# A four-layer graph network on one core: counts returned in pieces, a turned sum, queries normalised with nodes on partitions, differences and tables made in parts

### Which function is being tuned?

```python
# layer 0: attention over edges, sums by dst
q, k, v = (x @ W + b).reshape(N, 4, 16); nq, nk, npos = l2norm(q), l2norm(k), l2norm(pos_enc)
attn = einsum('phd,phd->ph', nq[dst], nk[src // 125] + npos[src % 125])
out0 = segment_sum(attn[..., None] * v[src // 125], dst).reshape(N, 64) @ Wo + bo
x = layernorm(x + out0 + x)
# layer 1: softmax over each dst, of leaky_relu(xl[src] + xr[dst] + edge_attr @ We.T) . att
out1 = relu(layernorm(segment_sum(alpha * xl[src], dst) + bias + x) * gamma + beta)
x = layernorm(x + out1)
# layer 2: a mean over edges of a small network
m = relu(concat(x[src], x[dst]) @ W1 + b1) @ W2 + b2
x = layernorm(x + segment_sum(m, dst) / max(count(dst), 1))
# layer 3: a mean of neighbours
x = layernorm(x + (segment_sum(x[src], dst) / max(count(dst), 1)) @ w_neigh.T + x @ w_self.T + b_self)
```

### What was edited?

1. The transposed x and the queries are made early in the set-up, nodes on partitions; their norms are one number for each node and head, and the normalised queries are turned afterwards. PSUM is cleared by matmuls with zeros in place of a memset.
2. The first two differences of counts are taken in four parts each, two parts ahead of the first matmul, the others between the first products.
3. The tables of layers 1 and 2 are copied and split by PSUM bank, with ScalarE taking a share. Layer 2's clearing and nearest rows no longer wait for the split, and its first ids are brought before layer 1's second pass.
4. Six eighths of the matrix return in 96 pieces of 128 KB, one beside each of the first 96 steps of layer 2; the store's layout is partition first. The last two eighths return behind x3.
5. Layer 2's sum is kept turned (features on partitions), and the transposes behind it are gone. Layer 3's own-row projection is put before its sums and the neighbour projection between them.
6. Some passes of the norms' inputs are merged or moved ahead of waits.

```diff
+HALF = NB * AB // 2
+PIECE = HALF // (NIX * GS)
+NPIECE = (NAB - 2) * 2 * NIX * GS
...
-        adj_dram = nc.dram_tensor("adjacency", (NAB, P, NB * AB), F32, kind="Internal").ap()
+        adj_dram = nc.dram_tensor("adjacency", (P, NAB, NB * AB), F32, kind="Internal").ap()
...
+            def batches(body, after, beside=None, turns=0):
+
...
+                            if also:
+                                also(t, u * GS + s)
...
+                turn(0, after[0], beside)
+                if beside:
+                    with sp.Fori(1, turns) as t:
+                        turn(t, after[0], beside)
+                with sp.Fori(max(turns, 1), NQ // (NIX * GS) - 1) as t:
                     turn(t, after[0])
                 turn(NQ // (NIX * GS) - 1, after[1])
...
+            for k in range(4):
+                wait_next("a_made")
+                load(a_dram.rearrange("(b p) c -> p b c", p=P)[:, k * NB // 4:(k + 1) * NB // 4, :],
+                     split(rows[:, k * 512:(k + 1) * 512], HID), "a_out")
+            sp.wait_ge(S("a_out"), 64)
             sp.wait_ge(S("tables_made"), 2)
-            for k in reversed(range(2, NAB)):
-                load(adj[:, k * NB * AB:(k + 1) * NB * AB], adj_dram[k], "adj_in")
+            adj_halves = adj[:, 0:NB * N].rearrange("p (m c) -> p m c", c=HALF)
+            kept_halves = adj_dram.rearrange("p k (f c) -> p (k f) c", c=HALF)
+
+            def reload(t, j):
+                here = slice(j * PIECE, (j + 1) * PIECE)
+                load(adj_halves[:, bass.ds(t + 4, 1), here].rearrange("p o c -> p (o c)"),
+                     kept_halves[:, bass.ds(t + 4, 1), here].rearrange("p o c -> p (o c)"), "adj_in")
             batches(lambda q, s, i: landed("l2", s, i),
-                    (lambda t, u: indices("l2", u, NIX * (t + 1) + u), lambda t, u: None))
-            done(sp, "l2_near_ps", NQ)
-            sp.wait_ge(S("agg_made"), 1)
-            for k in reversed(range(2)):
-                load(adj[:, k * NB * AB:(k + 1) * NB * AB], adj_dram[k], "adj_in0")
+                    (lambda t, u: indices("l2", u, NIX * (t + 1) + u), lambda t, u: None), reload, 2 * (NAB - 2))
...
             load(x3_dram.rearrange("(b p) c -> p b c", p=P), x[:, :, :], "x3_out")
             sp.wait_ge(S("x3_out"), 16)
             load(x3t[0:KVOL, :, :], x3_dram[0:NB * KVOL, :].rearrange("(i r) c -> r i c", r=KVOL), "x3t_in")
             load(x3t[KVOL:P, :, :], x3_dram[NB * KVOL:N, :].rearrange("(r i) c -> r i c", r=LEFT), "x3t_in")
+            done(sp, "l2_near_ps", NQ)
+            wait_next("aggT_half")
+            for k in reversed(range(2)):
+                load(adj[:, k * NB * AB:(k + 1) * NB * AB], adj_dram[:, k, :], "adj_in0")
...
 
+            wait_next("ident")
+            pe.wait_ge(S("x_in"), 16)
+            for b in range(NB):
+                last = pe.transpose(flat[0:C, 1024 + b * P:1024 + (b + 1) * P], x[:, b, :], ident[:, :])
+                if b % 4 == 3:
+                    last.then_inc(S("xT_ps"), 1)
+            pe.wait_ge(S("q_in"), 16 * NQW)
+            for b in range(NB):
+                if b % 4 == 0:
+                    wait_next("xT_made")
+                last = pe.matmul(flat[:, 1024 + b * P:1024 + (b + 1) * P], xT[:, b * P:(b + 1) * P], wq[:, :], start=True,
+                                 stop=True, skip_group_check=True)
+                if b % 4 == 3:
+                    last.then_inc(S("q_ps"), 1)
+            pe.matmul(ps[0:NI, 7, 0:2 * C], xT[:, 0:NI], wkv[0:C + 1, :], start=True, stop=True).then_inc(S("kv_ps"), 1)
+
...
             for made, at_, table in (("dstB_ps", 3072, dst_f), ("srcB_ps", 0, src_f)):
...
-            transpose_nodes(lambda b: x[:, b, :], C, "xT_ps")
...
-            for k in range(4):
-                wait_next("xT_made")
-                pe.matmul(ps[:, k, :], wq[:, :], xT[:, k * 512:(k + 1) * 512], start=True, stop=True) \
-                    .then_inc(S("qT_ps"), 1)
-            pe.matmul(ps[0:NI, 4, 0:2 * C], xT[:, 0:NI], wkv[0:C + 1, :], start=True, stop=True) \
-                .then_inc(S("kv_ps"), 1)
...
-            for k in range(4):
-                wait_next("sqT_made")
-                last = pe.matmul(ps[:, 4 + k, :], headmask[:, :], sqT[:, k * 512:(k + 1) * 512], start=True, stop=True)
-            last.then_inc(S("ss_ps"), 1)
...
+            wait_next("wt_made")
+            wait_next("stage_made")
+            for b in range(NB):
+                last = pe.transpose(acc[:, b * P:(b + 1) * P], qn[:, b * P:(b + 1) * P], ident[:, :])
+                if b % 4 == 3:
+                    last.then_inc(S("q_ps"), 1)
+            pe.wait_ge(S("q_taken"), 8)
+            wait_next("stage_made")
+            for k in range(8):
+                last = pe.matmul(ps[:, k, :], zeros[0:1, 0:P], zeros[0:1, :], start=True, stop=True,
+                                 skip_group_check=True)
+            last.then_inc(S("ps_zero"), 1)
...
-                done(pe, "adj_diff", NAB - 1 - max(2 * quarter, 1))
+                if n:
+                    done(pe, "adj_diff", NAB - 1 - max(2 * quarter, 1))
                 for p in range(PAIRS + 1):
                     m = n * (PAIRS + 1) + p
+                    if n == 0 and p < PAIRS and p % 2 == 0:
+                        done(pe, "first_diff", p // 2)
+                    if n == 0 and p == PAIRS:
+                        done(pe, "adj_diff", 1)
                     weigh(m, n, p, quarter)
                     if m:
...
+            project(lambda b: acc[:, b * P:(b + 1) * P], xT[0:C, :], w1a[:, :], P, ready="xT_made", bank_done="bank_ps")
+            project(lambda b: top[:, b * P:(b + 1) * P], xT, w1b[:, :], P, bank_done="bank_ps")
+            pe.wait_ge(S("a_made"), 4)
...
+            pe.wait_ge(S("bank_made"), 8)
+            wait_next("stage_made")
...
-                    last = pe.matmul(acc[:, bass.ds(known[s][j // DUO], HID)], oh[s % SLOTS][:, j, :], pay[s % SLOTS][:, j, :],
+                    last = pe.matmul(acc[:, bass.ds(known[s][j // DUO], P)], pay[s % SLOTS][:, j, :], oh[s % SLOTS][:, j, :],
...
-            wait_next("agg_made")
-            transpose_nodes(lambda b: rows2[:, b * P:(b + 1) * P], HID, "aggT_ps")
-            project(lambda b: acc[:, b * C:(b + 1) * C], aggT2, w2[:, :], C, "proj_ps", "aggT_made")
+            for b in range(NB):
+                if b % 8 == 0:
+                    wait_next("aggT_made")
+                if b % 8 == 4:
+                    wait_next("aggT_half")
+                last = pe.matmul(top[:, b * C:(b + 1) * C], aggT2[:, b * P:(b + 1) * P], w2[:, :], start=True, stop=True,
+                                 skip_group_check=True)
...
+            for b in range(NB):
+                if b % 4 == 0:
+                    done(pe, "xT_made_l3", b // 4)
+                last = pe.matmul(acc[:, b * C:(b + 1) * C], xT[:, b * P:(b + 1) * P], wns[:, C:2 * C], start=True,
+                                 stop=True, skip_group_check=True)
+            last.then_inc(S("self_ps"), 1)
+
+            def neighbours(n, quarter):
                 done(pe, "l3_aggT", n)
                 for b in range(4 * quarter, 4 * quarter + 4):
                     last = pe.matmul(acc[:, NB * C + b * C:NB * C + (b + 1) * C], aggT2[0:C, b * P:(b + 1) * P],
                                      wns[0:C, 0:C], start=True, stop=True, skip_group_check=True)
-            last.then_inc(S("proj_ps"), 1)
+                last.then_inc(S("self_ps"), 1)
+
+            order3 = (1, 2, 3, 0)
+            pe.wait_ge(S("x3t_in"), 32)
+            for n, quarter in enumerate(order3):
+                if quarter:
+                    pe.wait_ge(S("adj_in"), 16 * NPIECE)
+                else:
+                    pe.wait_ge(S("adj_in0"), 32)
+                for i in range(NB):
+                    last = pe.matmul(ps[0:C, 4 + quarter, :], x3t[:, i, :], adjB[:, 2 * quarter:2 * quarter + 2, i, :],
+                                     start=i == 0, stop=i == NB - 1, skip_group_check=True)
+                    if n and i == 3:
+                        neighbours(n - 1, order3[n - 1])
+                last.then_inc(S("l3_sum"), 1)
+            neighbours(3, order3[3])
...
+                wait_next("xT_ps")
+                act.activation(xT[0:C, k * 512:(k + 1) * 512], ps[0:C, 2 + k, :], ACT.Copy).then_inc(S("xT_made"), 1)
+            for k in range(4):
+                wait_next("q_ps")
+                act.activation(qn[:, k * 512:(k + 1) * 512], ps[:, 2 + k, :], ACT.Copy)
+                act.activation(split(sqT[:, k * 4 * C:(k + 1) * 4 * C], C), split(ps[:, 2 + k, :], P)[:, :, 0:C], ACT.Square) \
+                    .then_inc(S("q_taken"), 1)
...
-            root(nrmT, nrmT)
+            root(nrmq, nrmq)
+            for k in range(4):
+                wait_next("q_ps")
+                act.activation(nqT[:, k * 512:(k + 1) * 512], ps[:, k, :], ACT.Copy).then_inc(S("q_taken"), 1)
...
+            def low_part(k):
```

(171 more changed lines are left out.)

78 lines of the change are left out of this document (18 added, 60 removed).

### Where does the old version spend its time?

The page is one execution under the profiler, slowest core; times in us unless marked ns, Lnnn a source line. Parts: engine busy times, 40 slices in busy tenths (PEclk is TensorE's granted clock), DMA queues, the critical chain, the costliest instruction groups (busy, mean ns, idle before and its releaser), DMA issues.

```text
span 1836.0 us, 65798 instructions
## 1 busy us (share of the span) xinstructions
PE 1469.8 (80%) x22729; PEld 1184.6 (65%) x22730; DVE 1334.2 (73%) x2995; ACT 580.1 (32%) x1406; POOL 795.4 (43%) x797
## 2 busy tenths in 40 slices
PE   3566559958888888888816994589999999999786
PEld 2355443327767776776616993589999999999623
DVE  8676665368888888888888997667777777777602
ACT  0255540015444445444413221022333233323200
POOL 0000000017777777777500000557777777777100
PEclk9555559979999999999867997799999999999887
DMA  1000005315555455545402441653333333333300
GB/s 35 4 0 0 0 30 204 141 32 119 119 115 119 117 117 119 116 118 116 94 11 67 140 140 31 224 194 93 94 94 94 92 94 95 91 92 93 130 19 12
DMA packets 208517, 166.03 MB, mean 90 GB/s; under 512 B 120437, under 2 KB 193666, under 8 KB 206437
## 3 DMA queue, kind: packets, MB, share of 16 engines
q1 hardware_dynamic: 143285, 79.69, 14.9%
q10 hardware_dynamic: 40176, 46.88, 9.6%
q0 software_dynamic: 25024, 39.04, 9.1%
HBM read 127.11 MB, written 37.44 MB: 90 GB/s over the span
## 4 chain that ended last, share of the span: by engine, by line
PE 52%; DMA 18%; DVE 15%; issue 7%; POOL 3%; SPq 2%; ACT 2%; DVEq 0%; POOLq 0%; ACTq 0%
PE ps L561 12%; DMA adj<-xl_table,idx 9%; PE ps L868 8%; DMA xl_rows<-adj 7%; PE ps L806 6%; PE ps L547 5%; PE ps L687 3%; POOL adj L491 3%; PE ps L890 3%; DVE low L1272 3%; PE ps L835 3%; PE ps L671 3%; PE ps L697 2%; ACT adj L946 1%; DMA low<-step_ids 1%
## 5 line engine op out<-in xcount | busy, mean ns | idle before, releaser
L491 POOL DMA_INDIRECT adj<-xl_table,idx x374 | 385.5, 1031 | 513.7 <-DMA idx<-srcI 400.6
L491 POOL DMA_INDIRECT adj<-a_table,idx x408 | 405.5, 994 | 397.7 <-DMA a_table<-adj 254.3
L561 PEld LDWEIGHTS ps<-low,adj 128*128 128x128 bf16 x13152 | 455.4, 99 | 83.9 <-issue 45.5
L561 PE MATMUL ps<-low,adj 128*128 128x64 bf16 x13152 | 489.9, 195 | 16.4 <-DVE adj L1324 14.4
L1324 DVE TENSOR_TENSOR adj<-low,adj 128x512 bf16<-128x512 f16 x1104 | 426.3, 417 | 15.8 <-DMA low<-step_ids 15.5
L547 PE MATMUL ps<-low 128*128 x3288 | 419.4, 208 | 0.0
L547 PEld LDWEIGHTS ps<-low 128*128 128x128 bf16 x3288 | 292.9, 99 | 5.0
L868 PE MATMUL ps<-low 128*128 128x128 f32 x1088 | 246.7, 309 | 0.0
L1540 DVE TENSOR_TENSOR low<-ps,adj 128x384 f32<-128x384 f32 x136 | 75.7, 557 | 147.3 <-PE ps L835 147.3
L671 PE MATMUL ps<-low 128*128 128x128 bf16 x768 | 109.2, 295 | 80.9 <-issue 59.3
L868 PEld LDWEIGHTS ps<-low 128*128 128x128 f32 x1088 | 165.2, 192 | 4.8
(11 more groups left out here) (312 smaller groups left out, 1864.3 us busy)
## 6 DMA issues: line engine op xcount, KB each, us to landing
low<-step_ids ACTq DMA_DIRECT2D x244, 160.0 KB
xl_rows<-adj SPq DMA_DIRECT2D x136, 128.0 KB
adj<-xl_rows SPq DMA_DIRECT2D x136, 128.0 KB, 2.1
adjacency<-adj SPq DMA_DIRECT2D x8, 2048.0 KB, 7.7
adj<-adjacency SPq DMA_DIRECT2D x8, 2048.0 KB, 10.5
low<-step_ids ACTq DMA_DIRECT2D x35, 192.0 KB
adj<-a_table,idx POOLq DMA_INDIRECT x408
adj<-xl_table,idx POOLq DMA_INDIRECT x374
```

Source lines behind the costliest of these rows:

```text
L491: pool.indirect_dma_start(dst(r, j), None, table[:, :], bass.IndirectOffsetOnAxis(idx[u][:, r * G + j:r * G + j + 1], 0)) \
L561: last = pe.matmul(kv[s % SLOTS][:, C:2 * C], ohS[s % SLOTS][:, b, :], table(part, b), start=b == 0 and part == 0, stop=b == NB - 1 and pa ...
```

### What were the times without the change?

| | |
|---|---|
| median of three runs | 1831.87 us (1830.95 to 1833.65) |
| profiled execution's own time | 1837.75 us |
| its span | 1836.0 us |
| mean granted TensorE clock | 0.882 |

### What was predicted before the run?

One core was taken to run stages in series, so a stage's saving reaches the end unless the next waited for something else; the terms sum to -77 of 1831.87 us, giving 1755 us, range 1738 to 1779.

### What happened to the run time?

Run time went down by 3.1%.

The changed kernel takes 1775.85 us (median of four runs, 1773.18 to 1780.13) against 1831.41 us (1828.38 to 1833.65) for the kernel before: ratio 0.9692, interval 0.9674 to 0.9711, so 55.6 us less. The profiled executions differ by more, 1771.4 against 1836.0 us of span, 64.6: the one of before lay above its own median and the one of after was its fastest. Stretches taken from the two traces therefore add up to 64.6, and some 9 us of that is spread between executions.

A forecast was written before the change was run, and what follows sets the result against it.

The forecast's parts named there:

- set-up, to the first count: Before the first count: x turn and q product run while TensorE idles, short reciprocal; first count at 72 us, 19 us less.
- first differences: First attention quarter: TensorE needs a quarter of the two count differences, VectorE does the rest between products; 5 us less.
- first tables of layer 1: First tables: VectorE's and ScalarE's work is split by bank, but gathers start only a little earlier; 2 us less.
- norms ahead of layer 2: Second layer to third: normalisation loses some 3.6 us, part of a term of 16 us less.
- rest of layer 2's entry: Second layer to third: clearing no longer follows splitting, which overlaps projection; 12.4 us of a 16 us term.
- return in pieces: Layer 2's steps: 128 KB pieces over 96 steps end 12.16 and 13.50 us of waiting for step ids; 20 us less.
- end: Tail: a copy, transposes, most projections and two vector passes go, x3's return has no 4 MB beside it; 15 us less.
- The other side: Layer 2: pieces queued with indices and ids delay 96 steps by 0.9 us each, +86, about 1841 us; slower 0.03.

### Why was the prediction right, and where its terms were not?

The forecast was 1755 us, range 1738 to 1779, and faster with near certainty; the kernel took 1775.85. Direction and range held, the range by 3 us only: one of the four runs, of 1780.13 us, lies outside. The sum of the gains, 77 us, was too large by 21.

The main cause of the 55.6 us is that work and waits left a serial chain in five places, because work was put where another engine was idle or small loads no longer stood behind bulk loads. TensorE's idle time fell by 46.0 us and its busy time by 18.6 between the two traces. The largest place is the set-up, worth 18.9 us. Each part was put back alone in the changed kernel, or read in both traces; the table has the gain in us:

| part | forecast | both traces | put back alone |
|---|---|---|---|
| set-up, to the first count | 19 | 20.6 | 18.9 (12 to 26) |
| first differences | 5 | 5.9 | 4.8 (-2 to 11) |
| first tables of layer 1 | 2 | 2.5, within spread | not tried |
| norms ahead of layer 2 | 3.6 | 3.5 | not tried |
| rest of layer 2's entry | 12.4 | 10.1 | 7.9 (2 to 14) |
| return in pieces | 20 | 12.5 | 9.2 (3 to 15) |
| end | 15 | 11.0 | 9.2 (3 to 15) |

The five parts put back add up to 50.0 us; with the norms 53.5 of 55.6. Each has some 7 us to either side, so the agreement is loose.

- **Set-up: right in time, its working only in part.** It was said that the first count would come at 72 us; it came at 70.46. The largest part of the whole gain is here: with the old set-up alone put back the kernel took 1794.78 us, 18.9 more. The forecast named the 12.95 us reciprocal over 128x2048, a product and a clearing memset as what stood ahead of the first count. Only the first became short. With that reciprocal cut to 64 columns in the kernel before, the time fell by 7.1 us (4 to 10). There, TensorE's products for keys and values ran until 73.65 us beneath the reciprocal, and VectorE's next work that needs them began at 83.02, so at that clock not more than about 9 us of the row could go. The product still takes 2.36 us, and clearing takes 3.60 us of TensorE's time right ahead of the first count, where the memset took 3.48.

  The rest of the gain is order. From the turns of x to the first count 45.1 us passed, with 6.83 us of query products and 5.95 us of sums of their squares on the chain. The query products are now made early, and VectorE takes the sums in 1.22 us; from the products for keys to the first count only 15.7 us pass. The work ahead of that ends 8.8 us later, because VectorE now takes the norms there. So the gain is 29.4 less 8.8, 20.6 us. The nearness of 19 to it is partly luck, since two of the rows named did not become shorter.

  The Trainium skill ("VectorE: DVE Perf Modes", section "First, the fixed hardware budget") says that reciprocal is an iterated divide with a repeat count of 8; the trace shows only that it is the slower operation, with 12.95 us beside 2.29 us for a product of the same 128x2048.
- **First differences and norms: right.** The differences ahead of layer 0's first products went from 8.77 us to 2.51, and with both differences taken whole again the kernel took 1782.35 us, 4.8 more (-2 to 11); the traces settle it, with 5.9 us at that place. Merging some vector passes of the norms ahead of layer 2 and moving others took 28.36 to 24.87 us. That stretch lies between 24.86 and 24.88 us in all six traces with the change.
- **Entry to layer 2: right in kind, too large.** The sums are cleared without waiting for the split tables, as forecast. But TensorE does only one step's near rows (1.57 us) before it waits 7.46 us for the same split, which VectorE now does bank by bank until 1133.3 us. Before, it waited 10.88 us ahead of clearing and 4.6 behind it. Part of the wait was moved, not removed: 10.1 us instead of 12.4 in the traces, and with the old order alone put back the kernel took 1784.21 us, 7.9 more (2 to 14).
- **Return in pieces: the term with the largest error.** The step that failed was to add the two transfers on the chain of waits, 12.16 and 13.50 us, and to call 20 of their 25.7 us lost. A transfer on that chain is shown at its own length, even while the engine still has earlier work. In the 32.0 us of that stretch TensorE was busy for 22.93 us, and the waits list for it puts TensorE's waits on work that needs the ids at 9.1 us in four waits, which is the same idle time. That row was in the trace of before and is most of the price: the steps became 12.5 us shorter in the traces, and with six loads of 2 MB put back alone the kernel took 1787.0 us, 9.2 more (3 to 15). The other 3.4 us of the traces were not separated; the clock granted in the 32 us was 0.87 before and 0.95 after. The cause itself was right. With the six loads ahead of the steps, 18.3 us of VectorE's waits on ids were back, though the first ids were brought early; with ids brought late but pieces kept, there were none.
- **End: right in kind, too large.** The transposes, one copy and most of the projections left the tail; with the old end alone put back the kernel took 1785.4 us, 9.2 more (3 to 15). But the forecast also counted on x3 returning sooner without 4 MB beside it, and it took 8.60 us instead of 8.16. The 4 MB had not been beside it: in the kernel before the DMA engines had done with them by 1738 us (busy for 0.00 of the time from 1738 to 1742), and x3's return ran from 1746.29. It is after the change that they meet: the 4 MB are issued at 1692.28 us, while x3's return runs until 1695.29. The projections put between the sums of layer 3 also lengthen that stretch, from 57.0 to 60.8 us, so they were partly moved.
- **The other side did not come.** The strongest way to a slower kernel was said to be that the pieces, queued with indices and ids, delay 96 steps by 0.9 us each. With pieces beside the steps TensorE was busy for 63.77 of 64 us, without them for 63.87. These steps left two thirds of the DMA engines' time unused (busy for 0.33 without pieces, 0.46 with them) and had room for 128 KB each.

What stays open: counting takes 175.5 to 176.1 us in the five traces with the new set-up and 173.9 to 174.0 in the three with the old one, so the new set-up gives 1.5 to 2.2 us back there; why was not tried. Layer 1's tables and steps take 515.0 to 521.0 us in six executions of kernels that have the same ones, so the 2.5 us of the first tables were not separated from the spread. At the end, the turned sum, the moved projections and the later 4 MB were put back together only, so their shares are not known.

### What carries over to other kernels?

Price a wait by the idle time of the engine that sets the stage, from the waits list and the busy time in that window, and not by the length of the transfers on the chain: here 25.7 us of transfers stood for 9.1 us of waiting. Take the list for the stretch in question alone: one that started earlier had 13.7 us, with a wait of another cause in it. Send bulk data that is not wanted yet in pieces beside the steps when those leave DMA time free, so that small loads of the next step don't stand behind it. When work is put into another engine's idle time, look at what that engine will wait for next: a wait that ends with the same producer is only moved.

### What was not expected of the hardware?

- The same set-up work ran at different granted clocks in different executions: turning x took 3.62 us at about 0.51 of the full clock in the kernel before, and 2.87 us at about 0.84 in the changed kernel with the old set-up; the query products 7.04 and 4.39 us. Between the start of the turns and the long reciprocal 21.66 us passed in the one and 16.64 in the other, for the same work. After the change the set-up behind 45 us ran at 0.50, the lower of the two levels (1.2 GHz), with TensorE busy for 18.40 of 25.00 us. The Trainium skill ("TensorE: Matmul & The Clock Gate", section "What's actually happening") says that the lower level is the default, that activity releases it, and that the moment differs from run to run. The traces agree that it differs from run to run; but TensorE was busy for 16.63 of 17.00 us at 0.51 in the kernel before, so here being busy by the trace did not release it.
- Loads issued from two engines shared the transfers: with 12 MB queued from SyncE, ids of 160 to 192 KB queued from ScalarE took 12.16 to 14.26 us while the DMA engines were busy for 1.00 of the time at 392 GB/s. The Trainium skill ("DMA: Bandwidth & Descriptors", section "Issuing engines are not separate DMA queues") says that such transfers run on the same 16 engines and interleave; the traces agree: in the kernel before, ids issued at 1176.28 us had landed by 1188.44, while the 12 MB kept the DMA engines busy until 1209.3.
